# The quantized stage of a perceiver kernel: two of four convolution chunks on TensorE, chunk order 2 3 0 1

**Profiler page.** The page is one execution under the profiler, slowest core; times in us unless marked ns, Lnnn a source line. Parts: engine busy times, 40 slices in busy tenths (PEclk is TensorE's granted clock), DMA queues, the critical chain, the costliest instruction groups (busy, mean ns, idle before and its releaser), DMA issues.

```text
span 958.9 us, 24149 instructions
## 1 busy us (share of the span) xinstructions
PE 852.9 (89%) x10741; PEld 593.8 (62%) x10743; DVE 594.8 (62%) x1117; ACT 433.3 (45%) x599; POOL 296.2 (31%) x317
## 2 busy tenths in 40 slices
PE   8999999999999999999999786878998778978753
PEld 5577667767766776677677464746545567645642
DVE  4866766776677677667766635464586454354576
ACT  3556666565666566565656343204110122213343
POOL 4324523542453255235324234243001000042100
PEclk9999999999999999999999797778899687689865
DMA  8011011001101110110110000000000000000000
GB/s 323 1 37 36 3 36 36 31 7 37 36 1 36 37 36 3 36 36 2 36 36 2 2 1 1 3 1 3 1 0 1 1 1 1 1 1 2 2 1 22
DMA packets 4375, 21.26 MB, mean 22 GB/s; under 512 B 672, under 2 KB 1712, under 8 KB 4144
## 3 DMA queue, kind: packets, MB, share of 16 engines
q1 hardware_dynamic: 4272, 19.72, 5.7%
HBM read 19.19 MB, written 0.52 MB: 21 GB/s over the span
## 4 chain that ended last, share of the span: by engine, by line
PE 72%; DVE 14%; ACT 8%; issue 3%; POOL 2%; another core or an unknown queue 0%; DVEq 0%; ACTq 0%; POOLq 0%
PE PS L358 9%; PE PS L404 9%; PE PS L391 8%; PE PS L413 5%; PE PS L368 5%; PE PS L352 5%; PE PS L225 3%; ACT arena L443 3%; PE PS L386 2%; PE PS L681 2%; PE PS L1022 2%; PE PS L335 2%; PE PS L873 2%; DVE mx L481 2%; PE PS L422 1%
## 5 line engine op out<-in xcount | busy, mean ns | idle before, releaser
L481 DVE TENSOR_REDUCE mx<-PS 128x1 f32<-128x400 f32 (+1 forms) x480 | 252.0, 567 | 107.5 <-PE PS L368 103.6
L443 ACT ACTIVATE arena<-PS 128x2048 f32<-128x2048 f32 (+1 forms) x112 | 196.4, 1754 | 111.3 <-PE PS L391 111.3
L391 PE MATMUL PS<-Qz,kT 32*128 32x256 f32 (+1 forms) x1664 | 121.1, 376 | 0.0
L404 PE MATMUL PS<-arena 128*32 128x192 f32 (+3 forms) x3328 | 114.4, 277 | 0.1
L358 PE MATMUL PS<-early,arena 128*128 128x256 f32 (+1 forms) x416 | 112.6, 396 | 0.0
L404 PEld LDWEIGHTS PS<-arena 128*32 128x32 f32 (+1 forms) x3328 | 82.8, 110 | 41.7 <-issue 25.4
L391 PEld LDWEIGHTS PS<-Qz,kT 32*128 32x128 f32 (+1 forms) x1664 | 95.8, 182 | 1.4
L274 POOL TENSOR_TENSOR rstd<-rstd,vecs 128x4 f32<-128x4 f32 x22 | 22.7, 1038 | 238.3 <-DVE rstd L259 238.3
L368 PE MATMUL PS<-kTb,Qzb 32*128 32x400 bf16 (+1 forms) x480 | 89.8, 334 | 0.9 <-ACT arena L452 0.5
L358 PEld LDWEIGHTS PS<-early,arena 128*128 128x128 f32 (+1 forms) x416 | 69.5, 185 | 16.7 <-DVE mx L481 5.4
L532 POOL TENSOR_TENSOR arena<-arena 128x832 f32<-128x832 f32 (+2 forms) x48 | 56.8, 1183 | 20.6 <-ACT arena L463 18.1
(11 more groups left out here) (294 smaller groups left out, 1303.7 us busy)
## 6 DMA issues: line engine op xcount, KB each, us to landing
arena<-ctx_in SPq DMA_DIRECT2D x16, 768.0 KB
late<-late_in SPq DMA_DIRECT2D x1, 4941.0 KB, 18.3
early<-early_in SPq DMA_DIRECT2D x1, 960.0 KB, 5.2
arena<-ctx_in SPq DMA_DIRECT2D x16, 32.5 KB
out<-arena SPq DMA_DIRECT2D x2, 256.0 KB, 2.0
vecs<-vecs_in SPq DMA_DIRECT2D x1, 35.5 KB, 4.9
```

Of the source, the lines that this page charges most:

```text
L391: mm = pe.matmul(PS[0:r, g, (t % 2) * 256:(t % 2) * 256 + 256], kT[mpar][h, t * P:t * P + r], Qz[mpar][h, :, :], start=False, stop=True, s ...
L404: mm = pe.matmul(PV[32 * g:32 * g + 32, c0:c1], VK[mpar][0:r, t, 40 * g + w0:40 * g + w0 + 32], p[0:r, g, (t % 2) * 256 + c0:(t % 2) * 256 ...
L443: act.activation(PR[(mpar + i) % 2][0:r, :, 0:256 * len(ts)], PS[0:r, 0:4, 0:256 * len(ts)], ACT.Exp).then_inc(s["exp_done"], 1)
L481: dve.tensor_reduce(mx[:, g, pair, chunk:chunk + 1], J[:, 0:c.stop - c.start], AX_X, ALU.max)\
```

**Starting point.**

- median of 3 runs: 958.77 us (958.2 to 958.79)
- the profiled execution's own time: 960.8 us
- its span in the trace: 958.9 us
- TensorE matmul, busy: 852.9 us, 89%
- VectorE, busy: 594.8 us, 62%
- ScalarE, busy: 433.3 us, 45%
- the last 61 us (898 to 959): busy TensorE, VectorE, ScalarE: 29.85, 45.02, 24.61 us
- granted TensorE clock, 898 to 910, 910 to 920, 920 to 930, 930 to 940, 940 to 959 us: 0.93, 0.50, 0.72, 0.62, 0.50

**Reference program.**

```python
def act_quant(x):
    scale = 127.0 / jnp.clip(jnp.max(jnp.abs(x), axis=-1, keepdims=True), 1e-05)
    return jnp.clip(jnp.round(x * scale), -128, 127) / scale
...
def depthwise_conv1d(x_bcl, w, b):
    y = jax.lax.conv_general_dilated(x_bcl, w, window_strides=(1,), padding=[(1, 1)],
        dimension_numbers=('NCH', 'OIH', 'NCH'), feature_group_count=x_bcl.shape[1])
    return y + b[None, :, None]
h = bit_linear(x, w1)                     # 128 -> 512, x by act_quant, w1 to -1, 0, 1
h = depthwise_conv1d(h.transpose(0, 2, 1), conv_w, conv_b).transpose(0, 2, 1)
h = jax.nn.silu(h)
return bit_linear(h, w2)                  # 512 -> 128
```

**Modification.** Chunks 2 and 3 are convolved by TensorE: for each, three accumulating float32 matmuls with a diagonal matrix of a tap's weights (DIAG), over HP shifted by 0, 1 and 2 columns; ScalarE brings the sum with the bias from PSUM to CV. The chunks go in the order 2, 3, 0, 1. VectorE builds the six diagonal matrices once, in an earlier stage of the second half. Chunks 0 and 1 keep the old form. ScalarE's part up to the scaling has one `yield` less. The rounding constant is added in ScalarE's scaling of each quarter, and VectorE subtracts it and clips in one instruction where it had two; in the first quantization the same operations are grouped anew.

```diff
--- before.py
+++ after.py
@@ -130,6 +130,8 @@
         Wout, Wf, Wrot, FT = sb("Wout", [P, 3, 2, P]), sb("Wf", [P, 4, P]), sb("Wrot", [P, 2, P]), sb("FT", [64, 3 * P])
         perm = sb("perm", [P, 2, L])
         BR = qT0
+        DIAG = sb("DIAG", [P, 2, 3, P])
+        round_col = sb("round_col", [P, 1])
 
         BANK_O = 4
         PV = PS[:, BANK_O, :]
@@ -164,11 +166,11 @@
             "l_pe": ["proj a turned b", "proj a turned b", "up"],
             "l_act": ["in exp qst bd", "in exp qst bd", "tanh"],
             "l_dve": ["q cent soft am", "cent am soft", "silu"],
-            "b_pe": ["turned x5 spread back hid0 hid1 hid2 hid3 tok0 tok1 tok2 tok3 "
+            "b_pe": ["turned x5 spread back hid2 hid3 hid0 hid1 conv2 conv3 tok0 tok1 tok2 tok3 "
                      "hback0 hback1 down0 hback2 down1 hback3 down2 down3"],
-            "b_act": ["x5 invs xq mid0 mid1 mid2 mid3 tanh0 tanh1 tanh2 tanh3 "
+            "b_act": ["x5 invs xq mid2 mid3 tanh2 tanh3 mid0 mid1 tanh0 tanh1 "
                       "scaled0 scaled1 hq0 scaled2 hq1 scaled3 hq2 hq3"],
-            "b_dve": ["inv quant hp0 hp1 hp2 hp3 conv0 conv1 silu0 silu1 conv2 conv3 silu2 silu3 "
+            "b_dve": ["inv quant hp2 hp3 hp0 hp1 conv0 silu2 conv1 silu3 silu0 silu1 "
                       "rscale hq0 hq1 hq2 hq3"],
         }
 
@@ -1216,6 +1218,15 @@
                 dve.wait_ge(s["w_step"], 2 * i + 4)
                 dve.tensor_scalar(dst[:, :], src, 1.0, None, ALU.min).then_inc(s["w_ready"], 1)
 
+        def conv_weights_dve(dve):
+            dve.memset(round_col[:, :], ROUND)
+            dve.wait_ge(s["conv_ready"], 1)
+            for c in range(2):
+                for k in range(3):
+                    at_c = 3 * (c + 2) + k
+                    ins = dve.tensor_scalar(DIAG[:, c, k, :], ident, conv_h[:, at_c:at_c + 1], None, ALU.mult)
+            ins.then_inc(s["diag_ready"], 1)
+
         def bits_pe(pe, f):
             XAf = XA[:, fcols(f)]
             pe.wait_ge(*normed(10, f))
@@ -1239,13 +1250,20 @@
             yield 0
             pe.wait_ge(*at("b_act", f, 0, "xq"))
             pe.wait_ge(s["w_ready"], 2)
-            for c in range(4):
+            for c in (2, 3, 0, 1):
                 pe.matmul(bk(f, c), w1q[:, c * P:(c + 1) * P], XQ[f], start=True, stop=True).then_inc(s[f"b_pe{f}"], 1)
             yield 0
+            for c in (2, 3):
+                pe.wait_ge(*at("b_dve", f, 0, f"hp{c}"))
+                pe.wait_ge(s["diag_ready"], 1)
+                for k in range(3):
+                    mm = pe.matmul(bk(f, c).rearrange("p (b l) -> p b l", l=L), DIAG[:, c - 2, k, :], HP[f][:, c, :, k:k + L],
+                                   start=(k == 0), stop=(k == 2))
+                mm.then_inc(s[f"b_pe{f}"], 1)
             yield 0
             yield 0
             for t in range(4):
-                pe.wait_ge(*at("b_dve", f, 0, "silu3"))
+                pe.wait_ge(*at("b_dve", f, 0, "silu1"))
                 for c in range(4):
                     mm = pe.transpose(bk(f, t)[:, c * P:(c + 1) * P], CV[f][:, c, t * P:(t + 1) * P], ident)
                 mm.then_inc(s[f"b_pe{f}"], 1)
@@ -1283,26 +1301,31 @@
             act.wait_ge(*at("b_pe", f, 0, "back"))
             act.activation(XQ[f], bk(f, 3).bitcast(BF16)[:, 0:HALF], ACT.Copy).then_inc(s[f"b_act{f}"], 1)
             yield 0
-            for c in range(4):
+            for c in (2, 3):
+                act.wait_ge(*at("b_pe", f, 0, f"conv{c}"))
+                act.activation(CV[f][:, c, :], bk(f, c), ACT.Identity, bias=conv_h[:, 12 + c:13 + c]).then_inc(s[f"b_act{f}"], 1)
+            for c in (2, 3):
+                act.wait_ge(*at("b_act", f, 0, f"mid{c}"))
+                act.activation(TN[f][c % 2], CV[f][:, c, :], ACT.Tanh).then_inc(s[f"b_act{f}"], 1)
+            yield 0
+            for c in (0, 1):
                 act.wait_ge(*at("b_dve", f, 0, f"hp{c}"))
                 act.wait_ge(s["conv_ready"], 1)
                 act.activation(CV[f][:, c, :].rearrange("p (b l) -> p b l", b=8), HP[f][:, c, :, 1:65], ACT.Identity,
                                scale=conv_h[:, 3 * c + 1:3 * c + 2], bias=conv_h[:, 12 + c:13 + c]).then_inc(s[f"b_act{f}"], 1)
-            yield 0
-            for c in range(4):
+            for c in (0, 1):
                 act.wait_ge(*at("b_dve", f, 0, f"conv{c}"))
-                if c >= 2:
-                    act.wait_ge(*at("b_dve", f, 0, f"silu{c - 2}"))
+                act.wait_ge(*at("b_dve", f, 0, f"silu{c + 2}"))
                 act.activation(TN[f][c % 2], CV[f][:, c, :], ACT.Tanh).then_inc(s[f"b_act{f}"], 1)
-                if c % 2 == 1:
-                    yield 0
+            yield 0
             yield 0
 
             def scaled(t):
                 act.wait_ge(*at("b_dve", f, 0, "rscale"))
                 if t >= 2:
                     act.wait_ge(*at("b_dve", f, 0, f"hq{t - 2}"))
-                act.activation(HT[f][t % 2], bk(f, t), ACT.Copy, scale=q8[f][4][:, t:t + 1]).then_inc(s[f"b_act{f}"], 1)
+                act.activation(HT[f][t % 2], bk(f, t), ACT.Identity, scale=q8[f][4][:, t:t + 1], bias=round_col[:, :])\
+                    .then_inc(s[f"b_act{f}"], 1)
 
             def back(t):
                 act.wait_ge(*at("b_pe", f, 0, f"hback{t}"))
@@ -1340,11 +1363,11 @@
             scales(q_amax, q_scale, q_inv, "inv", None)
             dve.wait_ge(*at("b_dve", f, 0, "inv"))
             own(dve, dve.tensor_tensor(Y[f], psy, q_scale.unsqueeze(2).to_broadcast([P, 4, P]), ALU.mult))
-            own(dve, dve.tensor_scalar(Y[f], Y[f], ROUND, ROUND, ALU.add, ALU.subtract))
-            dve.tensor_scalar(YQ[f], Y[f], 127.0, -128.0, ALU.min, ALU.max).then_inc(s[f"b_dve{f}"], 1)
-            yield 0
-            yield 0
-            for c in range(4):
+            own(dve, dve.tensor_scalar(Y[f], Y[f], ROUND, ROUND + 127.0, ALU.add, ALU.min))
+            dve.tensor_scalar(YQ[f], Y[f], ROUND, -128.0, ALU.subtract, ALU.max).then_inc(s[f"b_dve{f}"], 1)
+            yield 0
+            yield 0
+            for c in (2, 3, 0, 1):
                 dve.wait_ge(*at("b_pe", f, 0, f"hid{c}"))
                 dve.wait_ge(*at("b_act", f, 0, "invs"))
                 dve.scalar_tensor_tensor(HP[f][:, c, :, 1:65], bk(f, c).rearrange("p (b l) -> p b l", l=L),
@@ -1357,17 +1380,18 @@
                 dve.scalar_tensor_tensor(CV[f][:, c, :], TN[f][c % 2], 1.0, CV[f][:, c, :], ALU.add, ALU.mult)\
                     .then_inc(s[f"b_dve{f}"], 1)
 
-            for c in range(4):
+            for c in (0, 1):
                 cv = CV[f][:, c, :].rearrange("p (b l) -> p b l", b=8)
                 dve.wait_ge(*at("b_act", f, 0, f"mid{c}"))
                 dve.wait_ge(*at("b_dve", f, 0, f"hp{c}"))
                 own(dve, dve.scalar_tensor_tensor(cv, HP[f][:, c, :, 0:L], conv_h[:, 3 * c:3 * c + 1], cv, ALU.mult, ALU.add))
                 dve.scalar_tensor_tensor(cv, HP[f][:, c, :, 2:2 + L], conv_h[:, 3 * c + 2:3 * c + 3], cv, ALU.mult, ALU.add)\
                     .then_inc(s[f"b_dve{f}"], 1)
-                if c % 2 == 1:
-                    silu(c - 1)
-                    silu(c)
-                    yield 0
+                silu(c + 2)
+            yield 0
+            silu(0)
+            silu(1)
+            yield 0
             for t in range(4):
                 dve.wait_ge(*at("b_pe", f, 0, f"tok{t}"))
                 ins = dve.tensor_reduce(r_amax[:, t:t + 1], bk(f, t), AX_X, ALU.max, apply_absolute_value=True)
@@ -1384,10 +1408,9 @@
             for t in range(4):
                 h = HT[f][t % 2]
                 dve.wait_ge(*at("b_act", f, 0, f"scaled{t}"))
-                own(dve, dve.tensor_scalar(h, h, ROUND, ROUND, ALU.add, ALU.subtract))
                 if t >= 2:
                     dve.wait_ge(*at("b_pe", f, 0, f"hback{t - 2}"))
-                dve.tensor_scalar(HTQ[f][t % 2], h, 127.0, -128.0, ALU.min, ALU.max).then_inc(s[f"b_dve{f}"], 1)
+                dve.tensor_scalar(HTQ[f][t % 2], h, ROUND, 127.0, ALU.subtract, ALU.min).then_inc(s[f"b_dve{f}"], 1)
                 if t >= 2:
                     final(t - 2)
                 if t % 2 == 1:
@@ -1492,6 +1515,8 @@
             yield from norm_dve(dve, f, 8, BR, at("stream", f, 0, "ffn"), CENT, gain=V["g3"])
             dve.wait_ge(*normed(8, f))
             dve.tensor_tensor(XB[:, c], XA[:, c], H[:, c], ALU.add).then_inc(s[f"stream{f}"], 1)
+            if f == 1:
+                conv_weights_dve(dve)
             yield 0
             yield from norm_dve(dve, f, 9, XB, at("stream", f, 0, "x4"), H)
             yield from attn_dve(dve, f, 2)
```

More of the change, by code:

```diff
@@ L1290, in bits_act @@
                                scale=conv_h[:, 3 * c + 1:3 * c + 2], bias=conv_h[:, 12 + c:13 + c]).then_inc(s[f"b_act{f}"], 1)
+            for c in (0, 1):
+                act.wait_ge(*at("b_dve", f, 0, f"conv{c}"))
+                act.wait_ge(*at("b_dve", f, 0, f"silu{c + 2}"))
```

(8 more changed lines are left out.)

**After the run.** Slower: a run takes 1.0% more time than it did.

The changed kernel took 972.77 us (median of 20 runs, 965.11 to 977.52), the kernel before, run beside it, 962.9 us (20 runs, 954.83 to 970.93). The ratio is 1.0102 with a 95% interval of 1.0079 to 1.0125: slower by 9.8 us, with 7.6 to 12.0 us inside the interval. Every ratio here is to the kernel before in runs made beside it (median 965.87 us for the first four experiments, 963.67 us for the fifth). A few executions of the kernel before, near 971 us at a granted clock of 0.898, are in a slower state and are left out, so a ratio is not exactly the quotient of two medians.

A forecast was written before the change was run, and what follows sets the result against it. A chain of dependent steps in the last 55 us, with ScalarE's order decisive, was taken to set the end: 958.8 + 9.0 (second half late) - 0.9 (rounding) + 0.7 (DIAG) = 967.6, shaded to 967 us, range 960 to 973.

The forecast's parts named there:

- A float32 matmul of 512 columns: TensorE's taps, six such matmuls per half: about 0.86 us each at full clock, near 1.7 us cold.
- middle tap at 8 us after the first HP tile: First half: HP tiles start at 904.97, taps run 905.8 to 911.0, ScalarE reaches chunk 0's middle tap at 913.
- quantization of the second half 3.5 us late: VectorE's second-half norm step waits behind the first half's SiLU of chunk 3, so its quantization comes 3.5 us late.
- 8 us of taps: Second half: TensorE's taps start after the down products, at about 936, and take 8 us, half cold, half warm, to 944.
- last SiLU 9 us late in all: Second half: convolution and SiLU steps end at 952.4 against 943.44 in the kernel before, 9 us late.
- The forecast's own pieces for this part: Second half: taps end at 944, then 0.6 us for each of four ScalarE steps and 5.8 us for the rest.
- Rounding: 0.9 us back: Final chain: VectorE loses one rounding step of 0.43 us per quarter, two on the chain, giving back 0.9 us.
- Building DIAG, the diagonal matrices: 0.7 us: Earlier than the last stage: building the DIAG tiles costs VectorE about 0.7 us.
- The way to the other side: Taps run warm, hidden under the other half's work; VectorE's relief, 3.0 us, and 0.9 us rounding give 955; faster 0.12.

The follow-up runs named there:

- the first four experiments: Changed kernel with: middle taps of chunks 0 and 1 first, 1.0011; one tap of three, 1.0009; all convolution on VectorE, 0.995; middle taps and both convolutions first, 1.0004.
- the fifth: Kernel before, with VectorE also building the six DIAG tiles and the rounding constant's column, which nothing uses: 964.98 us, ratio 1.0006.

**Why the prediction was right, and where its terms missed.**

The forecast was slower by 8.2 us on 958.8 us, at 967 us with a range of 960 to 973. Measured was 1.02% slower (0.79% to 1.25%), 9.8 us, at 972.77 us. The direction and the mechanism were right, the size a little low, and single terms were off both ways. Of the 5.8 us between 967 and 972.77, 4.1 us are the kernel before itself, which took 962.9 us in the 20 runs beside the changed one and not the 958.77 us of its first three; that the time still fell inside the range, by 0.2 us, is in part luck. In what follows the stage runs from the first half's first HP tile to the end of the last output step.

**The main cause.** ScalarE runs in program order, and the change put its middle taps of chunks 0 and 1, which need nothing from TensorE's taps, behind its copies of TensorE's results and two tanh. VectorE stood idle for 5.92 us in the first half of the tokens and 9.95 us in the second until the first of those middle taps was done. With those two instructions of each half moved ahead and nothing else changed, the stage took 51.56 us instead of 57.72 (51.48 before the change), and the ratio to the kernel before fell from 1.0102 (1.0079 to 1.0125) to 1.0011 (0.9973 to 1.0049). The length that the order exposed is that of the taps: with one matmul of three in the order as changed (the outer taps left out), the stage took 50.89 us.

The 6.2 us are a net figure, and so is the return to 51.5 us. With all convolution back on VectorE and the rest of the change kept, the stage took 48.14 us. So TensorE's convolution cost 9.6 us as ordered; moving the two instructions took back 6.2 of them, letting VectorE make both of its convolutions before any SiLU step another 2.1 (49.51 us), and 1.4 us were left.

**A float32 matmul of 512 columns at 0.86 us warm (granted clock 1.00) and 1.7 us cold (0.50).** Right. Six took 5.42 us at a granted clock of 1.00 in the first half. In the second, the first records came 0.85 us apart at 0.50 (two make 1.70 us) and the rest 0.43 us apart. Bf16 matmuls of the same columns at full clock took 0.81 us for three and 1.03 us for four, 0.22 us for one more. The Trainium skill's "FP8 and Floating Point Precision", section "TensorE Precision Notes", gives true float32 four passes through the array; 0.86 us against 0.22 us agrees.

**First half: middle tap at 8 us after the first HP tile, quantization of the second half 3.5 us late.** Nearly right. The middle tap started at 7.88 us; the quantization's first reduction came 14.86 us after the first HP tile instead of 12.11, 2.75 us late, and the second half's HP tiles 2.78 us late.

**Second half: 8 us of taps, last SiLU 9 us late in all.** Too much, by 1.9 us: the last SiLU was 2.78 + 4.32 = 7.1 us late. This is the term that was mis-sized, in three places. The taps took 6.69 us, 1.3 less than forecast: in the changed kernel the granted clock was 0.50 from 942.1 to 944.8 and 1.00 from 944.8 to 948.9 us, so about three of the twelve records ran cold, with TensorE at work since 940.48, where the forecast had half of them cold. They started 1.0 us earlier than forecast, counted from the first half's first HP tile (30.0 us, not 31.0). And from their end to the end of the last SiLU it was 8.9 us, not 8.4, as a copy of the first half (0.58 us) stood among ScalarE's steps. The forecast's own pieces for this part add up to 952.2, not 952.4.

**Rounding: 0.9 us back.** Right in the number, in part by luck: from the last SiLU to the last output 12.15 us instead of 13.01. It is made of three terms. VectorE lost one step of 0.43 us in each of the two rounds on the path. ScalarE's scaling of a quarter, now an Identity with a bias column where it was a Copy, rose from a median of 685 to 777 ns. And TensorE's first turning back of a quarter ran at a granted clock of 1.00 where it had run at 0.50, which gave 0.2 us; the two rows, before and changed:

```profile
950.29 0.61 PE L1258 MATMUL PS<-ident_b,arena 128*128 128x128 bf16 x4 [3.12 <-DVE arena L1390]
```

```profile
964.24 0.40 PE L1276 MATMUL PS<-ident_b,arena 128*128 128x128 bf16 x4 [2.75 <-DVE arena L1413]
```

In the kernel with the middle taps and both convolutions first, that turning ran at 0.50, and the stretch took 12.35 us: the rounding itself gave 0.7 us. "ScalarE: Activation LUTs" of the Trainium skill, section "What ACT_TABLE_LOAD costs", puts about 93 ns on each pointer operand of one column; the 92 ns here agree, though no run parts the bias column from the change of function.

**Building DIAG, the diagonal matrices: 0.7 us.** A little low: 1.0 us. Between two norms on either side of its place all six kernels that build it took 66.4 to 66.6 us, the kernel before 65.46 in the one execution that was profiled; built alone, in the kernel before, it gave 66.51.

**The way to the other side (taps hidden, 955 us).** It did not happen. With ScalarE's order mended and both convolutions of VectorE ahead of its SiLU steps, the stage fell to 49.51 us, 2.0 us below the kernel before, but VectorE still waited 5.17 us for the taps in the second half, and the stage was 1.4 us longer than with all convolution on VectorE. The time (ratio 1.0004, 0.9982 to 1.0027) shows no gain over the kernel before.

**What the forecast left out.** ScalarE's part has one step less, which also moved the scaling of the first half's third quarter ahead of the second half's middle taps. With all convolution back on VectorE and the rest of the change kept, this and the new rounding show as a gain: a stage of 48.14 us and a ratio of 0.995 (0.9911 to 0.9989). In the changed kernel the scaling is early too. TensorE began to turn that quarter back 3.1 us after the second half's first HP tile, where it was 5.3 us before, and its taps began earlier than the forecast had them. How much of the gain VectorE's wait for the taps hides is not measured.

**What stays open.** The terms seen in the traces sum to 6.24 us in the stage and 0.93 us in the stretch with DIAG, 7.2 us, just under the 7.6 us at the lower end of the interval. The middle, 9.8 us, leaves 2.6 us without a place. Building DIAG alone in the kernel before gave 1.0006 (0.9968 to 1.0044), which neither shows nor excludes it. The profiles can't tell either. A stretch of the earlier parts, from 562.16 to 842.37 us in the kernel before, took 280.2 us there, 282.2 in the changed kernel and 280.4 to 284.7 in the other kernels, and the granted clock from 600 to 700 us was 0.74 to 0.81.

**What to carry to other kernels.**

After moving work to another engine, go through each engine's program order and put the instructions whose inputs are early ahead of those that wait for the moved work. Here two such instructions of each half on ScalarE were worth 6.2 us in the stage. Then compare with the kernel that keeps the rest of the change and leaves the work where it was: here that one had the shortest stage, which the comparison with the kernel before hides, since the rest of the change brings gains of its own. Float32 taps as diagonal matmuls took 2.7 us a chunk at the full clock, and 3.2 to 3.6 us in the second half, against 1.5 us of VectorE for two outer taps; in none of the kernels here did VectorE have other work to fill all of them in the second half.

**What the runs showed of the hardware.**

The same twelve records of taps (six float32 matmuls of 512 columns) took 5.42 us in the first half of each kernel that had them all, at a granted clock of 1.00. In the second half they took 6.34 us with the middle taps first, 6.69 us in the changed kernel and 7.16 us with both convolutions first as well, by how early in them the clock rose from 0.50. What came after the taps of the first half differed with TensorE's idle time behind them. With both convolutions first it was idle for 2.33 us, and the first half's turned tokens took 1.96 us. With the middle taps first it was idle for 3.78 us, the clock was 1.00 until 920 and 0.55 from 920 to 922, and they took 3.56 us. In the changed kernel it was idle for 6.45 us, and they took 3.62 us (the rows below). That idle time alone does not settle it: in the kernel before they came 2.32 us after TensorE's last work and took 3.68 us, with the clock at 0.50 since 909.

```profile
925.74 1.12 PE L1234 MATMUL PS<-early,H 128*128 128x128 f32 x4 [6.45 <-DVE H L267]
...
927.50 3.62 PE L1268 MATMUL PS<-early,arena 128*128 128x128 f32 x16
```
